# Moving the down projection's two halves to other PSUM banks in a graph-attention and feed-forward kernel

## The diff under test

The first half of the down projection is written to TP[1] and the second to FB[0], where before they went to FB[0] and FB[1]; `stage_H` reads them there. The waits follow. `down` waits for the eviction of uT (TP[1] read out) before its first half and for the first operation of `stage_D` before its second. `rows_back` waits for the second `stage_H` operation of unit u-3 before its first half, and for `stage_D` alone before its second. `transpose_x` waits for the first `stage_H` operation of unit u-4 before it writes TP[1].

```diff
+        DN = [TP[1], FB[0]]
...
-                    V.scalar_tensor_tensor(res[par][:, j, :], FB[j][:], rs2[par][:, j:j + 1], x1[par][:, j, :],
+                    V.scalar_tensor_tensor(res[par][:, j, :], DN[j][:], rs2[par][:, j:j + 1], x1[par][:, j, :],
                                            ALU.mult, ALU.add).then_inc(res_s, 1)
...
-            def transpose_x(q, par, quant):
+            def transpose_x(q, par, quant, after_down):
                 u = num(q, par)
                 pe.wait_ge(xn_s, 2 * u + 2)
                 for b in range(2):
                     if quant and b == 0:
                         pe.wait_ge(xqT_s, u - 2)
+                    elif after_down and b == 1:
+                        pe.wait_ge(res_s, 2 * (u - 4) + 1)
                     else:
                         at_least(pe, uT_s, 4 * (u - 1) + 2 + 2 * b)
...
             def down(q, par):
                 u = num(q, par)
                 pe.wait_ge(q2T_s, u + 1)
-                pe.wait_ge(sg_s, 2 * min_unit(u + 2) + 2)
-                for j in range(2):
-                    T.matmul(FB[j][:], q2T[j * FF:(j + 1) * FF, :], wdT[j * FF:(j + 1) * FF, :], start=True,
+                for j in range(2):
+                    if j == 0:
+                        pe.wait_ge(uT_s, 4 * min_unit(u + 3) + 4)
+                    else:
+                        pe.wait_ge(sg_s, 2 * min_unit(u + 2) + 1)
+                    T.matmul(DN[j][:], q2T[j * FF:(j + 1) * FF, :], wdT[j * FF:(j + 1) * FF, :], start=True,
                              stop=True).then_inc(dn_s, 1)
 
             def rows_back(q, par, after_down):
                 u = num(q, par)
                 for j in range(2):
-                    if after_down:
-                        pe.wait_ge(res_s, 2 * (u - 3) + 1 + j)
+                    if after_down and j == 0:
+                        pe.wait_ge(res_s, 2 * (u - 3) + 2)
                     else:
                         at_least(pe, sg_s, 2 * (u - 1) + 1 + j)
...
-                run(0, transpose_x, live(3))
+                run(0, transpose_x, live(3), live(4))
```

## The computation

```
def _L0_gnn_ref(h, src, dst, ...):
    q, k, v = h @ Wq, h @ Wk, h @ Wv                     # 8 heads
    e = einsum('ehd,ehd->eh', k[src], q[dst]) / sqrt(64)
    attn = segment softmax of e over dst
    a = segment_sum(attn[:, :, None] * v[src], dst)      # 2,500 edges, dst sorted
    x = layernorm(h + a @ Wo, ln1_g, ln1_b)
    f = relu(x @ W1 + b1) @ W2 + b2                      # 512 -> 32 -> 512
    return layernorm(x + f, ln2_g, ln2_b)

def _L0_ffn_ref(x, w_up, w_down):
    h = relu(_bitlinear(x, w_up))                        # 512 -> 32, quantised rows, ternary weights
    h = clip(round(h), -128, 127)
    return _bitlinear(h, w_down)                         # 32 -> 512

x = x + _L0_gnn_ref(layernorm(x), src, dst, ...)         # x is (10000, 512) float32
x = x + _L0_ffn_ref(layernorm(x))
```

## The kernel as it stood

| | before |
|---|---|
| time, median of 3 | 709.69 us (709.54 to 710.36) |
| profiled execution, its own time | 708.69 us |
| its span | 707.0 us |
| TensorE matmul busy | 593.2 us, 84% |
| VectorE busy | 584.8 us, 83% |
| GpSimd (POOL) busy | 507.6 us, 72% |
| ScalarE busy | 469.2 us, 66% |
| down projection, L1039 | 80 matmuls, median 385 ns |
| chain that ended last | PE 48%, issue 15%, DVE 15%, POOL 10%, ACT 9% |

### Profiler output for the unedited kernel

How to read it: one execution, slowest core, us unless ns; L and a number is a source line. 1 busy time by engine, 2 the same in 40 slices (tenths; PEclk the granted TensorE clock), 3 DMA queues, 4 the chain that set the end, 5 groups by cost and what they waited for, 6 DMA issues and landing times.

```text
span 707.0 us, 12023 instructions
## 1 busy us (share of the span) xinstructions
PE 593.2 (84%) x3238; PEld 426.7 (60%) x3238; DVE 584.8 (83%) x1500; ACT 469.2 (66%) x1003; POOL 507.6 (72%) x605
## 2 busy tenths in 40 slices
PE   2599989989999899899899989998569999999520
PEld 1487776766777667667767767776345555555310
DVE  5636798998999988989979979789879989989761
ACT  0226597686886886776868858777566676776740
POOL 7256777888888888778787878587657767767531
PEclk9999999999999999999999989999779999999855
DMA  3712212232132232232321321134223333341101
GB/s 112 224 60 86 67 56 88 75 107 74 61 105 75 94 106 85 88 96 70 96 83 60 105 74 60 59 110 148 86 75 106 105 128 111 100 146 59 61 30 52
DMA packets 27047, 63.32 MB, mean 90 GB/s; under 512 B 6589, under 2 KB 11845, under 8 KB 26958
## 3 DMA queue, kind: packets, MB, share of 16 engines
q0 software_dynamic: 16640, 51.96, 22.7%
q1 hardware_dynamic: 10358, 10.84, 5.0%
HBM read 37.02 MB, written 21.01 MB: 82 GB/s over the span
## 4 chain that ended last, share of the span: by engine, by line
PE 48%; issue 15%; DVE 15%; POOL 10%; ACT 9%; DVEq 1%; DMA 0%; ACTq 0%; POOLq 0%
PE bank L1110 17%; PE bank L1153 9%; PE bank L1030 5%; PE bank L1012 4%; PE bank L1050 3%; DVE sb L430 2%; POOL out_dram L865 2%; ACT sb L718 2%; DVE sb L386 2%; ACT sb L635 2%; PE bank L1039 2%; PE bank L1129 2%; DVE sb L376 1%; DVE sb L524 1%; ACT sb L642 1%
## 5 line engine op out<-in xcount | busy, mean ns | idle before, releaser
L1110 PE MATMUL bank<-sb 128*128 128x256 f32 x640 | 152.3, 394 | 0.7 <-ACT sb L723 0.7
L1110 PEld LDWEIGHTS bank<-sb 128*128 128x128 f32 x640 | 123.1, 197 | 18.9 <-ACT sb L723 1.1
L856 POOL DMA_INDIRECT sb<-in_x_dram,sb x80 | 86.4, 1080 | 28.8 <-issue 28.0
L865 POOL DMA_INDIRECT out_dram<-sb x80 | 82.4, 1031 | 32.7 <-issue 28.0
L829 POOL TENSOR_TENSOR sb<-sb 128x1024 f32<-128x1024 f32 x40 | 94.4, 2361 | 6.0 <-DVE sb L376 6.0
L635 ACT ACTIVATE sb<-sb 128x512 int16<-128x512 f32 x80 | 60.5, 804 | 40.7 <-POOL sb L841 40.6
L834 POOL TENSOR_TENSOR sb<-sb 128x6 f32<-128x6 f32 x41 | 57.1, 1394 | 40.9 <-DVE sb L402 40.5
L1030 PE MATMUL bank<-sb 128*96 128x256 f32 x320 | 84.8, 412 | 0.7 <-issue 0.7
L665 ACT ACTIVATE sb<-bank,sb 128x256 f32<-128x256 f32 x160 | 76.4, 554 | 2.9 <-PE bank L1012 2.9
L1129 PE MATMUL bank<-sb 128*128 128x256 f32 x320 | 75.9, 386 | 0.0
L1153 PE MATMUL bank<-sb 128*128 128x512 f32 x160 | 75.1, 602 | 0.0
(11 more groups left out here) (189 smaller groups left out, 1202.1 us busy)
## 6 DMA issues: line engine op xcount, KB each, us to landing
sb<-sb SPq DMA_DIRECT2D x10, 512.0 KB, 3.2
sb<-in_x_dram,sb POOLq DMA_INDIRECT x120, 3.5
out_dram<-sb POOLq DMA_INDIRECT x80, 2.8
sb<-in_L_gnn_Wk_dram SPq DMA_DIRECT2D x1, 1024.0 KB, 6.2
sb<-in_L_gnn_Wq_dram SPq DMA_DIRECT2D x1, 1024.0 KB, 5.2
sb<-in_L_gnn_Wv_dram SPq DMA_DIRECT2D x1, 1024.0 KB, 5.3
sb<-in_L_gnn_Wo_dram SPq DMA_DIRECT2D x1, 1024.0 KB, 6.3
sb<-in_dst_dram SPq DMA_DIRECT2D x1, 390.6 KB
```

What stands on the lines that cost most here:

```text
L856: G.indirect_dma_start(xin[par][:, j, :], None, x[:, :], bass.IndirectOffsetOnAxis(ap=rows_i[:, 2 * u + j:2 * u + j + 1], axis=0)).then_in ...
L865: G.indirect_dma_start(out[:, :], bass.IndirectOffsetOnAxis(ap=sct_i[:, 2 * u + j:2 * u + j + 1], axis=0), res[par][:, j, :], None, bounds ...
L1110: last = T.matmul(EB[m % 2][:, side * ROWS:(side + 1) * ROWS], w[:, k, m * P:(m + 1) * P], hT[:, side, k, :], start=(k == 0), stop=(k == K ...
```

## On the chip

New time over old: 1.0063, so slower.

The changed kernel took 713.63 us (median of 10 runs, 711.10 to 714.00), against 709.62 us before (10 runs beside them, 705.29 to 713.38). The ratio is 1.0063, with a 95% interval of 1.0035 to 1.0090: slower, by about 4 us, where 708.0 us was forecast. The profiled execution took 711.10 us with a span of 709.3 us; it is at the low end of its kernel (the one before took 708.69 us), so the two traces show some 2.4 us of the 4.

A forecast was written before the change was run, and what follows sets the result against it. The early start was taken to count only where TensorE leads from there to the end, at the seams. 2.1 us gained minus 0.3 us lost gave 1.8 us, about 707.9 us; predicted 708.0 us, range 706.0 to 710.0.

The forecast's parts named there:

- The early start itself: Down projection no longer waits for VectorE's last L376 operation (16 times, 29.2 us); TensorE may start about 0.7 us sooner.
- Three seams at 0.7 us each, 2.1 us in all: At 502.04, 518.27 and 663.29 us (drain), L376's wait ends last; an earlier down projection gains 0.7 us each, 2.1 us.
- The row turning loses 0.3 us: Row turning's first half waits for both L430 results; at 654.70 us it starts 0.7 us later, 0.3 us counted lost.
- The edge steps stay as they are: In repeated edge steps the down projection waits 0.53 us for ScalarE's L680 and TensorE is busy nearly throughout: no change.
- In the softmax steps TensorE comes late to the down projection, so they neither gain nor lose: In softmax steps TensorE mostly reaches the down projection late, for its own work; no gain counted there.
- The strongest way to the other side: No gain: seam savings absorbed by TensorE's queue or POOL wait, row turning loses 0.7 us in some softmax steps; 710.3 us.

## Looking back

### Why the prediction was wrong

The main cause of the slowdown is TensorE's clock in the softmax steps. With the second half of the down projection released by VectorE's first L376 operation and not the last, TensorE no longer waits there in these steps (it had waited in six of them, 5.1 us in all), comes sooner to the next waits for ScalarE, and its granted clock falls to 1.2 GHz more often: 10 falls with 34.1 us in these steps of the trace, against 5 with 20.5 us. The timed runs show that this one wait does it: with the new banks and all their waits kept, and this one wait put back to the last operation, the kernel took 710.03 us with a mean granted clock of 0.939; with the early wait in the softmax steps alone, 712.98 us and 0.931. And with matmuls that nobody reads put into the idle time at two of the waits for ScalarE, the changed kernel went from 713.63 to 708.11 us at 0.942. The looped edge steps add 1.15 us by another way, told below.

Why the clock falls more often with the early wait is not shown as firmly. Near the fall at 147 us TensorE's wait of 0.61 us went and one of 0.46 us came, next to two that stood there before (0.46, 1.46 and 0.41 us within 4 us, against 1.43 and 0.69 us). But only two of the ten falls have this added wait ahead of them, and with the late wait kept another execution fell behind 1.43 and 0.69 us too, where the kernel before did not. Short waits of TensorE are what the falls come behind; which of them brings one is open.

The Trainium skill, "TensorE: Matmul & The Clock Gate", section "A second HAM failure mode: psum-queue depth-cycling", tells of short idle times between groups of matmuls that are frequent enough to make the clock fall and rise again. The traces here agree: no single idle time near the fall at 147 us was over 1.46 us.

Point by point:

- *The early start itself.* Forecast: the down projection no longer waits for VectorE's last L376 operation, which it did 16 times and for 29.2 us, and may start about 0.7 us sooner; the new wait for the copy of uT is never the last. The start is right: at the first seam the second half began 0.80 us after L377 had begun, where before both began 1.55 us after it. The 16 times hold weight loads too; 10 down projections had waited, for 22.4 us, and 3 did after, for 7.1 us. The wait for the copy is right for the order, but not for the cost.
- *Three seams at 0.7 us each, 2.1 us in all.* The direction is right. In the profiled execution the two steps at the seam behind the softmax steps gave 0.49 and 0.22 us and the one in the drain 0.75 us, 1.46 us in place of 2.1. That size is of one execution: the four steps of that seam took 58.61 us here and 57.75 and 57.28 us in two other kernels with the early wait, against 59.06 to 59.49 us in five with the late one, so they gave 0.5 to 2.2 us where two times 0.7 us was forecast.
- *The row turning loses 0.3 us.* Right: it waited 1.11 us at 658 us where it waited 0.45, and that step took 12.77 us in place of 12.53. It took 12.77 us in each of the six kernels with the new wait of the row turning, and 12.53 us in both without it. Elsewhere it cost nothing that shows: with it kept and the early wait undone the softmax steps took 407.26 us, against 407.53 before.
- *The edge steps stay as they are.* Wrong. They took 13.28 us in place of 13.14, because the down projection has three waits ahead of it in place of two. ScalarE had always made that copy before, so the wait releases nothing later. But in the eight looped edge steps its value depends on the loop's counter, and it brings TensorE's queue one register instruction of 42 ns, behind the wait for q2T that ends last. The kernel before with just this wait added took 13.25 us a step, with the down projection 0.10 us later in seven of the eight, and the new banks with two waits took 13.14 us. In the changed kernel the eight steps make 1.15 us. In the edge step behind the loop, where the value is a fixed number, the added wait cost nothing: 0.69 us from the turn of q2 to the down projection with and without it. The Trainium skill, "Perfetto Trace Analysis", section "Identifying Dependency Chains", says that an instruction which waits on several engines may get EventSemaphore instructions ahead of it. The trace agrees for the steps outside the loops, where 14 event-semaphore instructions carry the waits of the down projection, with the added wait and without it; in the looped steps it is the register instruction that comes on top.
- *In the softmax steps TensorE comes late to the down projection, so they neither gain nor lose.* This is the step that failed. It came late in most of the 25, but in six it waited, and time saved where it isn't needed was taken as worth nothing, up or down. Without a fall of the clock it is so: the first five steps agree within 0.02 us. But the early wait changed when TensorE is idle, and the clock went with it. The 25 steps took 3.02 us more in the traces, and with the early wait in these steps alone the kernel took 2.9 us more than without it (1.0 to 4.6 us).
- *The strongest way to the other side.* It had the loss at 710.3 us, through the row turning. The loss was larger and came by the clock, which the forecast did not name, though the page before has the granted clock at 0.8 in one slice of the softmax part.

The sum of the traces: -0.57 + 3.02 - 0.71 + 1.15 - 0.52 = +2.37 us, with the sum of the forecast at -1.8. The first term is not explained by the change: the time up to the first step was anything from 74.5 to 77.3 us in the eight traces. The rest up to 4 us is that the profiled execution of the changed kernel lay 2.53 us under its median (711.10 against 713.63 us) and that of the kernel before 0.93 us under its own (708.69 against 709.62 us).

What stays open: which of the falls a given execution gets, and why more with the early wait. The kernel before ran from 705.61 to 713.48 us with clocks from 0.945 down to 0.926, with nothing changed in it.

### What to carry to other kernels

Before an early start off the critical path is counted as harmless, see where the engine will wait instead: on TensorE it can change how often the granted clock falls. One trace of each kernel is not enough to see this; compare the mean granted clock and the time of some ten runs. Count the waits that a change adds to the busiest engine inside a loop, met or not, and drop those that another wait already implies by the order of an engine.

### What the runs showed of the hardware that was not expected

- Useless work can save time. Three 512-column matmuls in a block, over 2.6 us of TensorE's time, took the changed kernel from 713.63 to 708.11 us.
- A met wait of TensorE costs about 0.1 us in a looped step, where its value depends on the loop's counter and a register instruction comes with it (0.69 to 0.79 us from the turn of q2 to the down projection), and nothing in the edge step behind the loop, where the value is fixed (0.69 us both times). Its place did not matter in the looped edge steps: between the two matmuls it stretched the pair from 0.39 to 0.50 us, ahead of them it delayed both. The wait and its register instruction were not tried apart, nor was a place ahead of the wait that ends last.
- The same idle times can be followed by the lower clock in one execution and not in another: waits of 1.43 and 0.69 us around 148 us were followed by a granted clock of 0.57 from 149 to 153 us in one kernel, and of 1.00 in the kernel before.
- The lower clock is recorded after the first of the idle time, so the cause of a fall is looked for ahead of it: the idle times lay between 144.1 and 147.9 us, and from 142 to 146 us the granted clock was still 1.00.
